# Twenty unread row gathers on GpSimd, and sixteen register-addressed copies on each other engine, ahead of a graph kernel's first edge pass

### Which function is being tuned?

```python
h = jnp.maximum(_layernorm(x, axis=-1), 0.0)
# layer 0
out = jnp.zeros_like(h).at[dst].add(h[src] * (edge_attr_6 @ W_rbf.T))
x = x + silu(out @ W1.T + b1) @ W2.T + b2
h = jnp.maximum(_layernorm(x, axis=-1), 0.0)
# layer 1
messages = silu(concat([h[src], h[dst], edge_attr_16]) @ W1 + b1) @ W2 + b2
agg = jax.ops.segment_sum(messages, dst, num_segments=12500)
x = x + silu(concat([h, agg]) @ W3 + b3) @ W4 + b4 + h
```

### What was edited?

SP loads two small tiles first: 128 rows of ids, and one row of 32 node numbers. POOL makes four gathers from `x` ahead of its share of each of the five pieces, into `lhs`, where nothing reads them. SP copies 16 rows of `x`, at addresses from registers, into `win_b`, after the weights and ahead of its first store. ACT, DVE and PE each make 16 small copies (PE: matmuls) at register addresses, between the load of the sweep count and their first edge work. SP waits for the gathers and the row copies before it reads the sweep count, and DVE waits for the other engines' copies before its first edge sweep.

```diff
+EARLY_ROWS = ((128, 128, 127, 127), (126, 126, 125, 125), (124, 124, 122, 122), (121, 121, 120, 120), (112, 112, 64, 64))
@@ sync
+            sp.dma_start(early_ids[:, :], ids[0:P, :]).then_inc(early_loaded, 16)
+            sp.dma_start(early_row[:, :], ids[0:2, :].rearrange("a b -> (a b)").rearrange("(o n) -> o n", o=1)
+                         ).then_inc(early_loaded, 16)
             for n in range(PIECES):
...
+            sp.wait_ge(early_loaded, 32)
+            for lot in range(2):
+                _, rows = nc.values_load_multi_w_load_instructions(
+                    early_row[0:1, 8 * lot:8 * lot + 8], engines=(mybir.EngineType.SP,), min_val=0, max_val=N_NODES - 1,
+                    skip_runtime_bounds_check_because="node numbers")
+                for e, row in enumerate(rows):
+                    sp.dma_start(win_b[e:e + 1, lot, :], x[bass.ds(row, 1), :]).then_inc(early_rows, 16)
             sp.wait_ge(zeros_ready, 1)
...
+            sp.wait_ge(early_gathered, 16 * EARLY)
+            sp.wait_ge(early_rows, 16 * 16)
             n_sweeps = sweeps(sp)
@@ gpsimd
+            pool.wait_ge(early_loaded, 32)
+            slot = 0
             for n in range(PIECES):
+                for rows in EARLY_ROWS[n]:
+                    pool.indirect_dma_start(
+                        out=lhs[0:rows, slot // 8, (slot % 8) * HID:(slot % 8 + 1) * HID], out_offset=None, in_=x,
+                        in_offset=bass.IndirectOffsetOnAxis(ap=early_ids[0:rows, slot % K:slot % K + 1], axis=0),
+                    ).then_inc(early_gathered, 16)
+                    slot += 1
                 end = (n + 1) * PIECE_TILES
                 pool.wait_ge(norm_ready, n + 1)
@@ scalar (vector the same with tensor_copy)
+            act.wait_ge(early_loaded, 32)
+            act.wait_ge(acc_zeroed, 1)
+            for lot in range(2):
...
+                for e, column in enumerate(columns):
+                    nc.scalar.copy(early_tile[:, 8 * lot + e:8 * lot + e + 1], acc[:, bass.ds(column, 1)]
+                                   ).then_inc(early_columns, 1)
@@ vector
+            dve.wait_ge(early_columns, 32)
+            dve.wait_ge(early_products, 1)
             edge_sweeps(0, block_part0, (4, 6, 7), {0: (4,), 1: (6, 7)})
@@ tensor
+                for e, column in enumerate(columns):
+                    last = nc.tensor.matmul(psum[:, 4, 32 * lot + 4 * e:32 * lot + 4 * e + 2], ident_h[:, :],
+                                            by_half[:, bass.ds(column * 2, 2)], start=True, stop=True)
```

More of the change, by code:

```diff
@@ L59 @@
 WINDOW = P - N_EF
+EARLY_ROWS = ((128, 128, 127, 127), (126, 126, 125, 125), (124, 124, 122, 122), (121, 121, 120, 120), (112, 112, 64, 64))
+EARLY = sum(len(rows) for rows in EARLY_ROWS)
 MIN_P = FULL // 3
@@ L155, in gnn_kernel @@
         b_stage = node_h[0:ROWS, 2048:2560]
+        early_ids = sb("early_ids", [P, 2 * K], I32)
+        early_row = sb("early_row", [1, 32], I32)
+        early_loaded = sem("early_loaded")
+        early_gathered = sem("early_gathered")
+        early_rows = sem("early_rows")
+        early_columns = sem("early_columns")
+        early_cast = sem("early_cast")
+        early_products = sem("early_products")
+        early_tile = sb("early_tile", [P, 64])
         zeros = onehot[:, :, :, :].rearrange("p a k w -> p (a k w)")[0:WINDOW, 0:HID]
@@ L510, in _ @@
             early = steer(act)
+            act.wait_ge(early_loaded, 32)
+            act.wait_ge(acc_zeroed, 1)
+            for lot in range(2):
+                _, columns = nc.values_load_multi_w_load_instructions(
+                    early_row[0:1, 8 * lot:8 * lot + 8], engines=(mybir.EngineType.Activation,), min_val=0, max_val=N_NODES - 1,
+                    skip_runtime_bounds_check_because="node numbers")
+                for e, column in enumerate(columns):
+                    nc.scalar.copy(early_tile[:, 8 * lot + e:8 * lot + e + 1], acc[:, bass.ds(column, 1)]
+                                   ).then_inc(early_columns, 1)
             def copy_sums(layer, g):
@@ L909, in _ @@
             dve.wait_ge(bias_added, PIECES)
+            dve.wait_ge(early_loaded, 32)
+            for lot in range(2):
+                _, columns = nc.values_load_multi_w_load_instructions(
+                    early_row[0:1, 8 * lot:8 * lot + 8], engines=(mybir.EngineType.DVE,), min_val=0, max_val=N_NODES - 1,
+                    skip_runtime_bounds_check_because="node numbers")
+                for e, column in enumerate(columns):
+                    nc.vector.tensor_copy(early_tile[:, 16 + 8 * lot + e:16 + 8 * lot + e + 1], acc[:, bass.ds(column, 1)]
+                                   ).then_inc(early_columns, 1)
+            dve.wait_ge(early_columns, 32)
+            dve.wait_ge(early_products, 1)
             edge_sweeps(0, block_part0, (4, 6, 7), {0: (4,), 1: (6, 7)})
@@ L925, in _ @@
             early = steer(pe)
+            pe.wait_ge(early_loaded, 32)
+            pe.wait_ge(acc_zeroed, 1)
+            by_half = acc[:, :].bitcast(BF16)
+            for lot in range(2):
+                _, columns = nc.values_load_multi_w_load_instructions(
+                    early_row[0:1, 8 * lot:8 * lot + 8], engines=(mybir.EngineType.PE,), min_val=0, max_val=N_NODES - 1,
+                    skip_runtime_bounds_check_because="node numbers")
+                for e, column in enumerate(columns):
+                    last = nc.tensor.matmul(psum[:, 4, 32 * lot + 4 * e:32 * lot + 4 * e + 2], ident_h[:, :],
+                                            by_half[:, bass.ds(column * 2, 2)], start=True, stop=True)
+            last.then_inc(early_products, 1)
             def turn(q, i, r):
```

### What did one profiled run look like?

How to read it: one execution, slowest core, us unless ns; L and a number is a source line. 1 busy time by engine, 2 the same in 40 slices (tenths; PEclk the granted TensorE clock), 3 DMA queues, 4 the chain that set the end, 5 groups by cost and what they waited for, 6 DMA issues and landing times.

```text
span 4098.0 us, 57740 instructions
## 1 busy us (share of the span) xinstructions
PE 3010.3 (73%) x18158; PEld 2735.5 (67%) x18158; DVE 1296.8 (32%) x2524; ACT 776.7 (19%) x1499; POOL 3050.5 (74%) x3166
## 2 busy tenths in 40 slices
PE   0877778778787787787767777777777777777777
PEld 0766767667676676776756666666666666666666
DVE  6233333333333333333322222222222222222222
ACT  2011011101101010110122222222222222222222
POOL 5777777777777777777757777777777777777776
PEclk9966565665655556656678888888888888888887
DMA  6222222222222222222222222222222222222222
GB/s 150 56 61 60 66 61 60 63 63 61 60 63 63 61 61 65 61 61 63 64 58 65 69 67 67 67 69 67 67 66 69 67 67 66 69 67 66 67 69 56
DMA packets 257701, 271.20 MB, mean 66 GB/s; under 512 B 117080, under 2 KB 203266, under 8 KB 257604
## 3 DMA queue, kind: packets, MB, share of 16 engines
q0 software_dynamic: 100096, 205.00, 19.2%
q1 hardware_dynamic: 144348, 59.42, 6.2%
q10 hardware_dynamic: 13225, 6.40, 0.6%
HBM read 244.89 MB, written 25.66 MB: 66 GB/s over the span
## 4 chain that ended last, share of the span: by engine, by line
POOL 71%; issue 25%; SPq 1%; PE 1%; DMA 1%; POOLq 0%; DVE 0%; ACT 0%; DVEq 0%; ACTq 0%
POOL gath L461 71%; SPq L318 1%; SPq L182 0%; POOLq L470 0%; DMA node_x<-in_x 0%; PE psum L971 0%; POOLq L459 0%; PE psum L997 0%; DVE stats L651 0%; DMA gath<-h_table,idst 0%; DMA idst<-in_ids 0%; DMA hi_row<-hi_table 0%; DMA gath<-a_table,idst 0%; PE psum L1017 0%; PE psum L1024 0%
## 5 line engine op out<-in xcount | busy, mean ns | idle before, releaser
L461 POOL DMA_INDIRECT gath<-a_table,idst x1564 | 1524.9, 975 | 504.9 <-issue 476.3
L461 POOL DMA_INDIRECT gath<-h_table,idst x1564 | 1496.5, 957 | 492.7 <-issue 476.0
L971 PE MATMUL psum<-onehot,gath 128*128 128x112 f32 x6256 | 1237.4, 379 | 454.4 <-DVE gath L781 453.3
L971 PEld LDWEIGHTS psum<-onehot,gath 128*128 128x128 f32 x6256 | 1163.7, 286 | 495.2 <-DVE gath L781 494.9
L781 DVE TENSOR_TENSOR gath<-gath,psum 128x1024 f32<-128x1024 f32 x392 | 477.5, 1218 | 2685.6 <-DMA gath<-h_table,idst 1223.8
L952 PE MATMUL psum<-w_rbf_s,lhs 6*128 6x128 f32 x3128 | 594.0, 362 | 75.7 <-DMA lhs<-in_rbf 75.7
L952 PEld LDWEIGHTS psum<-w_rbf_s,lhs 6*128 6x128 f32 x3128 | 545.0, 266 | 109.2 <-DMA lhs<-in_rbf 75.7
L935 PE MATMUL psum<-ident_h,onehot 128*112 128x128 bf16 x1564 | 166.5, 268 | 465.8 <-DVE onehot L769 465.8
L935 PEld LDWEIGHTS psum<-ident_h,onehot 128*112 128x112 bf16 x1564 | 138.8, 170 | 495.6 <-issue 495.6
L955 PE MATMUL psum<-win_b,lhs 128*128 128x128 f32 x3128 | 441.4, 298 | 2.8 <-ACT lhs L602 2.8
L769 DVE TENSOR_TENSOR onehot<-rel,iota_w 128x896 f32<-128x896 f32 x392 | 427.0, 1089 | 14.4
(11 more groups left out here) (85 smaller groups left out, 1474.3 us busy)
## 6 DMA issues: line engine op xcount, KB each, us to landing
gath<-h_table,idst POOLq DMA_INDIRECT x1564, 2.5
gath<-a_table,idst POOLq DMA_INDIRECT x1564
lhs<-in_ef SPq DMA_DIRECT2D x195, 64.0 KB, 2.0
win_b<-b_table SPq DMA_DIRECT2D x196, 56.0 KB, 1.8
idst<-in_ids SPq DMA_DIRECT2D x390, 8.0 KB, 1.6
node_x<-in_x SPq DMA_DIRECT2D x5, 1120.0 KB
b_table<-node_h ACTq DMA_DIRECT2D x25, 224.0 KB
a_table<-node_h SPq DMA_DIRECT2D x25, 224.0 KB
```

What stands on the lines that cost most here:

```text
L461: pool.indirect_dma_start(out=gath[0:rows, r, t, :], out_offset=None, in_=table, in_offset=bass.IndirectOffsetOnAxis(ap=idst[0:rows, r, t: ...
L971: last = nc.tensor.matmul(ps_sum, gath[0:rows, r, t, :], onehot[0:rows, r % 2, t, :], start=(t == 0), stop=(t == k - 1))
```

### How long did it take before?

| | before |
|---|---|
| median of 3 runs | 4098.92 us (4094.7 to 4100.94) |
| span of the profiled execution | 4098.0 us, 57740 instructions |
| POOL busy | 3050.5 us, 74% of the span |
| PE busy | 3010.3 us, 73% |
| DVE busy / ACT busy | 1296.8 us / 776.7 us |
| chain that ended last | POOL 71%, issue 25% |

### What was predicted before the run?

POOL's gather rate, 1.25 us each, was taken to bound the kernel, with SP setting the first gather's start. Terms -11.1 + 0.7 + 8 + 4 gave about +2 us: 4101 us, range 4089 to 4114; within 0.2% at 0.6, slower 0.25.

### What happened to the run time?

About level: a run takes 0.31% more time than it did.

| | before | after |
|---|---|---|
| median, both timed together | 4100.94 us (7 runs) | 4114.49 us (4110.04 to 4117.61, 7 runs) |
| ratio, 95% interval | | 1.0031 [1.0021, 1.0042] |
| span of the profiled execution | 4098.0 us | 4108.0 us |
| first gather from `h_table` starts | 75.78 us | 94.62 us |
| first gather from `h_table` lasts | 12.06 us | 12.05 us |

The changed kernel is slower, by 0.31% or some 13 us. The median of the runs is half a us above the upper end of the range that was given.

The account below looks back on a forecast made before the run.

Parts of the forecast that it names:

- gain of 11.1 us: First gather from `h_table`: its 12.06 us, if paid once by whichever gather comes first, is paid early while POOL idles.
- costs of 12.7 us: Ahead of the first gather, on SP's queue: 0.7 us small loads, 8 row copies, 4 early gathers' DMA load.
- That POOL's rate carries any delay of its first gathers to the end: From first gather to nearly the end: one gather every 1.25 us, so moving the first gathers moves the end equally.
- SP's row copies, about 8 us: SP's queue right ahead of its stores: sixteen copies take 6.5 us, two lots of register loads 1 to 2 more.
- The early gathers' load on the DMA engines, 3 to 5 us: Before SP's stores: 1.2 MB at 195 GB/s takes 6 us of DMA time, of which 3 to 5 reach SP.
- The two small loads at SP's head, 0.7 us: At the start of SP's queue: the two added loads delay it by 0.7 us.
- POOL's delay and the copies on the other engines stay hidden: Before the first gather: POOL's some 6 us fit in its 16.34 us wait; copies end before the first chunk's gathers.
- The one way to a slower end that the prediction named: Early gathers crawl in full DMA queues, POOL's last piece passes SP's last store: start some 25 us later, 4113 us.

### Why was the prediction right or wrong?

The prediction said about +2 us, within 0.2% as likeliest: a gain of 11.1 us on the first gather, against costs of 12.7 us ahead of it. The measured ratio is 1.0031 [1.0021, 1.0042], some 13 us slower, where it had given one chance in four. The gain did not come at all. The main cause of the slower time is the start of the first gather from `h_table`, on which the rest follows at one gather per 1.25 us: it moved from 75.78 to 94.62 us, since SP's loads of `x` ended 8.6 us later beside the early gathers and its row copies held its stores up by another 8.8 us. With the row copies alone taken away it stands at 86.40 us, with the early gathers alone taken away at 86.84, with both away at 75.82, as before. The copies on ACT, DVE and PE do not touch it. That the prediction's costs alone, +12.7 us, come to what was measured is chance: the start moved by 18.84 us, and part of that came back later.

- **That POOL's rate carries any delay of its first gathers to the end: right in kind, too strict in size.** Of 18.84 us, 10.0 us were left in the two profiled executions, and about 13 in the medians. Between the two traces 3.2 us came back in the pause between the layers, 2.7 in layer 1 and 3.3 at the end. The first and the last of these are stretches in which PE's work, not POOL's rate, sets the time: PE was busy for 17.22 of 29.5 and 13.59 of 20.4 us before, POOL for 0.90 in each, at a granted clock of 0.62 and 0.58 before and 0.68 and 0.80 after. The end was 17.0 us at 0.80 in all three traces with early gathers, and also with no part of the change but DVE's bias adds cut; it was 20.3 to 20.4 us at 0.58 in the other four. So it goes with the clock, and whether the change moves the clock is not settled. Nor is another account: with neither gathers nor row copies the kernel's ratio to before was 0.9990 [0.9981, 0.9999], some 4 us faster at an unchanged start, and counted from there the 18.8 us of delay cost some 17, good to about 6; the cut of DVE's bias adds moved the second gather by 10.7 us and the kernel by about 9. By these the rule holds nearly whole.
- **The gain of 11.1 us, "if this is paid once, by whichever gather comes first": wrong, the step that failed.** An early gather did come first, took 1.13 us, and the first one from `h_table` still took 12.05. The 12 us are no start-up cost. POOL's gather waits for DVE's five bias adds, 13.75 us of additions with both inputs in SBUF, and ends 0.9 to 1.0 us after the last of them both before and after the change. With these adds cut to a twentieth in the kernel before, the same gather took 1.51 us, the second one started 10.7 us earlier, and the kernel took 4088.98 us, ratio 0.9978 [0.9968, 0.9989]. The Trainium skill has this on its page SBUF — State Buffer, section "Who interferes with whom": a DVE instruction with two SBUF inputs contends with a GpSimd instruction that reads SBUF. The traces agree, the gather's list of rows being in SBUF. The same section reports a DVE `tensor_tensor` that did not stall a DMA, and infers that the making of descriptors needs only the write side; that does not carry over to these indirect gathers, as the measured 12 us against 1.51 show.
- **SP's row copies, about 8 us: right.** From the first issue to the last they took 7.80 us, each 0.22 to 0.29 us long and mostly 0.41 after the one before, with the second lot's register load of 0.79 us among them; the first lot's stands ahead, and the whole took 8.8 us. Without them the first store was issued 8.15 us earlier and the gather started 8.22 us earlier. On their own, without the early gathers, the start was 11.0 us late.
- **The early gathers' load on the DMA engines, 3 to 5 us: right in kind, too small.** Taking them away moved the start by 7.78 us, and on their own they cost 10.6. The term was worked out by bytes (for 2314 rows; there are 2338), and bytes are not what counts. With twenty gathers of 128 rows, 9.5% more bytes, SP's last load of `x` ended at 35.10 instead of 40.45 us and the start came 5.78 us earlier. So most of the cost is in the odd row counts.
- **The two small loads at SP's head, 0.7 us: not seen in the start.** With neither gathers nor row copies it was 75.82 us, against 75.78 and 76.55 in two traces of before.
- **POOL's delay and the copies on the other engines stay hidden: right** for the start. POOL's normalisation ended at 68.97 us instead of 59.44, 9.5 us later where some 6 were forecast, and POOL then idled 25.66 us. The one way to a slower end that the prediction named, POOL's last piece finishing after SP's last store and so a time of 4113 us, came near the measured 4114.49 by luck: POOL was done in time, and SP's queue was late by itself.

Why odd row counts cost so much can be read from the early gathers' own durations: 127 rows take 2.56 us, 122 take 1.67, 124 take 1.29 to 1.37, 125 take 1.21, 126 take 1.00 to 1.08, 128 take 0.95, so it is not the number of rows. The Trainium skill gives a rule on its page DMA: Bandwidth & Descriptors, section "Why a DMA increments its semaphore by 16 and not by 1": a DMA goes to the largest number of engines up to 16 that divides the slowest dimension of both of its sides, 127 partitions to one, with an exception for some direct copies. By that rule the fullest engine gets 127, 61, 31, 25, 9 and 8 rows of gathers of 127, 122, 124, 125, 126 and 128. An estimate from it and the traces: by the gathers of 128 and 127 rows, (2.56 - 0.95) / (127 - 8) = 13.5 ns for each further row on the fullest engine; then 61 rows come to 1.67 us, 31 to 1.26 and 25 to 1.18, close to the traces. The trace does not list the engines one by one. What the gathers of 128 rows show is that the loads of `x`, beside which all 16 engines are full (a mean DMA share of 1.17 from 20 to 40 us), wait less when the gathers are even; whether they wait for the fullest engine or for the greater number of packets, 1600 against 640, no run here separates.

### What carries over to other kernels?

A long first instruction is not yet a start-up cost: lay the other engines' timelines beside it and see what ends about one normal duration before it does. Here the way to the 11 us would be to keep DVE's long two-input additions off the time of the first gathers; no run moved them, but cutting them gave about 9 us. What is put on SP's queue ahead of the stores that everything waits for cost nearly its whole issue time, 8.2 of 8.8 us. And gathers of odd row counts beside full DMA engines cost more than their bytes: 5.78 us of the start came back when every gather had 128 rows.

### What had not been expected of the hardware

- A gather of 127 rows held GpSimd 2.55 us, one of 128 rows 0.95; 2338 rows in uneven lots made 1600 packets, 2560 rows in lots of 128 made 640.
- An addition on DVE with both inputs in SBUF held a gather for as long as such additions followed each other: 12.06 us in place of 1 to 1.5. With them cut, a comparison of 1.09 us did the same on a small scale: the gather lasted 1.51 us and ended 1.03 us after it.
- The end behind the last gather took 17.0 us at a granted TensorE clock of 0.80 in four traces and 20.3 to 20.4 us at 0.58 in the other four, though the work is the same; a difference of this size can hide a change of a few us in a time of 4100. No kernel was seen at both.
